# Expert biases loaded by a transfer of their own, and expert weights packed to 2,048 bytes a partition

**Trace summary.** The page is one execution under the profiler, slowest core; times in us unless marked ns, Lnnn a source line. Parts: engine busy times, 40 slices in busy tenths (PEclk is TensorE's granted clock), DMA queues, the critical chain, the costliest instruction groups (busy, mean ns, idle before and its releaser), DMA issues.

```text
span 381.8 us, 8569 instructions
## 1 busy us (share of the span) xinstructions
PE 338.2 (89%) x2076; PEld 280.1 (73%) x2076; DVE 299.2 (78%) x916; ACT 167.2 (44%) x275; POOL 224.1 (59%) x220
## 2 busy tenths in 40 slices
PE   5988899999999999999998997999999999999200
PEld 2335686886876867868868986799999999999200
DVE  3778889989899899899895765966777777777187
ACT  2566595574864854756633212212121221122272
POOL 4360003875857857848576573767777777777400
PEclk9999999999999999999999999999999999999855
DMA  8999896995995987969959968889999999996197
GB/s 303 364 426 407 337 368 231 357 415 229 415 407 233 419 339 299 420 234 402 409 235 394 377 212 249 227 248 318 289 298 303 290 302 280 293 295 182 38 387 263
DMA packets 45561, 119.28 MB, mean 312 GB/s; under 512 B 7641, under 2 KB 19566, under 8 KB 37346
## 3 DMA queue, kind: packets, MB, share of 16 engines
q1 hardware_dynamic: 29090, 97.21, 68.2%
q10 hardware_dynamic: 11520, 13.26, 11.6%
q0 software_dynamic: 4928, 8.54, 6.1%
HBM read 104.02 MB, written 16.65 MB: 316 GB/s over the span
## 4 chain that ended last, share of the span: by engine, by line
DVE 39%; PE 35%; DMA 11%; ACT 8%; issue 4%; SPq 2%; POOL 1%; POOLq 0%; ACTq 0%; DVEq 0%
DVE adj_low L792 20%; PE bank L1206 8%; PE bank L1087 6%; DMA adj_ring<-adj_t 6%; PE bank_pair L1220 5%; PE bank L1220 4%; DMA expert_answers<-adj_ring,ans 4%; ACT adj_high L652 3%; ACT payload L667 3%; PE bank L1200 2%; PE bank_pair L1217 2%; PE bank L1217 2%; DVE x_sb L1025 2%; DVE x_sb L803 2%; DVE adj_ring L828 2%
## 5 line engine op out<-in xcount | busy, mean ns | idle before, releaser
L792 DVE TENSOR_TENSOR adj_low<-adj_ring,adj_high 128x2048 fp32r<-128x2048 f32 x47 | 106.8, 2285 | 12.4 <-ACT adj_high L652 12.3
L589 POOL DMA_INDIRECT dispatched_rows<-payload,slot x64 | 93.5, 1460 | 31.5 <-issue 17.2
L652 ACT CAST adj_high<-adj_ring 128x2048 fp32r<-128x2048 f32 x47 | 89.5, 1906 | 45.1 <-DMA adj_ring<-adj_t 23.6
L594 POOL DMA_INDIRECT expert_answers<-adj_ring,ans x90 | 88.5, 983 | 30.3 <-issue 16.8
L1101 PE MATMUL bank<-adj_high,z_hi 128*128 128x512 f32 (+1 forms) x200 | 79.4, 401 | 0.8 <-ACT adj_high L652 0.8
L1102 PE MATMUL bank<-adj_high,z_lo 128*128 128x512 f32 (+1 forms) x200 | 74.7, 377 | 0.0
L1087 PE MATMUL bank<-adj_ring,z_sb 128*128 128x128 f32 (+2 forms) x240 | 63.5, 414 | 5.3 <-DVE z_sb L778 3.6
L987 DVE TENSOR_SCALAR adj_ring<-bank,adj_ring 128x128 f32<-128x128 f32 x184 | 56.0, 346 | 8.9 <-PE bank L1206 5.8
L1206 PE MATMUL bank<-xt_sb,adj_ring 128*128 128x128 f32 x368 | 56.2, 275 | 0.2 <-ACT xt_sb L679 0.2
L1087 PEld LDWEIGHTS bank<-adj_ring,z_sb 128*128 128x128 f32 x240 | 35.7, 191 | 26.1 <-issue 21.6
L1105 PE MATMUL bank<-adj_low,z_hi 128*128 128x512 f32 (+1 forms) x200 | 50.7, 378 | 0.2 <-DVE adj_low L792 0.2
(11 more groups left out here) (157 smaller groups left out, 419.9 us busy)
## 6 DMA issues: line engine op xcount, KB each, us to landing
adj_ring<-adj_t SPq DMA_DIRECT2D x64, 1024.0 KB, 8.7
adj_ring<-w_pack SPq DMA_DIRECT2D x52, 257.5 KB
adj_ring<-w_pack ACTq DMA_DIRECT2D x40, 257.5 KB
dispatched_rows<-pad_rows SPq DMA_DIRECT2D x8, 528.0 KB, 14.8
adj_ring<-expert_answers SPq DMA_DIRECT2D x8, 512.0 KB, 6.6
adj_ring<-dispatched_rows SPq DMA_DIRECT2D x52, 66.0 KB
adj_ring<-dispatched_rows ACTq DMA_DIRECT2D x40, 66.0 KB
out<-x_sb SPq DMA_DIRECT2D x8, 256.0 KB, 4.2
```

The costliest lines, as they stand in the source:

```text
L589: pool.indirect_dma_start(rows, bass.IndirectOffsetOnAxis(ap=slot[:, b, t, k:k + 1], axis=0), payload[:, b, t, k, :], None).then_inc(scatt ...
L594: pool.indirect_dma_start(y_tok, bass.IndirectOffsetOnAxis(ap=ans[:, s:s + 1], axis=0), y_sb[:, s, :], None, bounds_check=N * K - 1, oob_i ...
L652: nc.scalar.copy(high[:, m % PARTS], adj_sb[:, slot_of(g, k)]).then_inc(hi_ready, 1)
L792: v.tensor_tensor(low[:, m % PARTS], adj_sb[:, slot_of(g, k)], high[:, m % PARTS].bitcast(F32), ALU.subtract).then_inc(lo_ready, 1)
```

**Starting point.**

| what | value |
|---|---|
| time, median of 3 runs | 385.62 us |
| time of the profiled execution | 383.72 us |
| span of the profiled execution | 381.8 us |
| TensorE busy, share of the span | 338.2 us, 89% |
| VectorE busy | 299.2 us, 78% |
| GpSimd busy | 224.1 us, 59% |
| ScalarE busy | 167.2 us, 44% |
| bytes moved, packets | 119.28 MB, 45,561 |
| loads of packed weights | 52 by SyncE, 40 by ScalarE, 257.5 KB each |
| loads of rows | 52 by SyncE, 40 by ScalarE, 66.0 KB each |

**Task.**

```python
scale = jnp.reciprocal(jnp.sum(adj, axis=1) + beta)
agg = adj @ x + beta[:, None] * x
x = x + (scale[:, None] * agg @ kernel + bias)      # on the layer norm of x
...
logits = xf @ Wr + br
topk_logits, topk_idx = jax.lax.top_k(logits, TOP_K)  # TOP_K = 2
gates = jax.nn.softmax(topk_logits, axis=1)
...
for e in range(E):                                   # E = 64
    h = jax.nn.relu(xf @ W1[e] + b1[e])              # 128 -> 256
    y = h @ W2[e] + b2[e]                            # 256 -> 128
    out = out + combine[:, e:e + 1] * y
```

**Patch.** The packed weights of an expert lose their last three columns (two of b1, one of b2), so that a partition's part is 512 numbers, 2,048 bytes, in place of 515 numbers, 2,060 bytes. The slots of the weights, at the start of their buffer, then lie at multiples of 2,048 bytes from it. The three columns become an array and a buffer of their own, and each tile's load gets a third transfer of 128 times 12 bytes. The first reader of a slot waits for 48 in place of 32, since each transfer adds 16.

```diff
-B1_COL = H + HC * D
-B2_COL = B1_COL + HC
-WCOLS = B2_COL + 1
+WCOLS = H + HC * D
+BIASES = HC + 1
...
+        b_sb = in_ring(SLOTS * BIASES, "p (s c) -> p s c", s=SLOTS)
...
         def load_weights(eng, start, s):
             eng.dma_start(w_sb[:, s], w_pack[bass.ds(start // EXPERT_ROWS, 1)].rearrange("a p c -> (a p) c")).then_inc(tile_in[s], 16)
+            eng.dma_start(b_sb[:, s], b_pack[bass.ds(start // EXPERT_ROWS, 1)].rearrange("a p c -> (a p) c")).then_inc(tile_in[s], 16)
...
                     last = v.tensor_scalar(h_sb[:, s % DEEP, c, :], up_ps[s % 2][:, c * P:(c + 1) * P],
-                                           w_sb[:, s, B1_COL + c:B1_COL + c + 1], 0.0, ALU.add, ALU.max)
+                                           b_sb[:, s, c:c + 1], 0.0, ALU.add, ALU.max)
...
-                pe.wait_ge(tile_in[s], turn * 32 + 32)
+                pe.wait_ge(tile_in[s], turn * 48 + 48)
...
-                mm(y, w_sb[:, s, B2_COL:B2_COL + 1].to_broadcast([P, P]), ident[:], start=True, stop=False)
+                mm(y, b_sb[:, s, HC:BIASES].to_broadcast([P, P]), ident[:], start=True, stop=False)
...
-        "w_pack": np.concatenate([w1, w2, b1, b2], axis=2),
+        "w_pack": np.concatenate([w1, w2], axis=2), "b_pack": np.concatenate([b1, b2], axis=2),
```

More of the change, by code:

```diff
@@ L175, in after, with program @@
         self.eng.wait_ge(self.sem, self.n)
-def program(nc, x, adj_t, gnn_w, gnn_b, beta, wr, br, w_pack, out):
+def program(nc, x, adj_t, gnn_w, gnn_b, beta, wr, br, w_pack, b_pack, out):
     rows = nc.dram_tensor("dispatched_rows", [E * EXPERT_ROWS, ROW], F32).ap()
```

**Effect.** Slower: a run takes 5.8% more time than it did.

The changed kernel took 408.77 us (median of 4 runs, 405.43 to 409.96) against 385.97 us for the kernel before in the same comparison: a ratio of 1.0577, with a 95% interval of 1.0492 to 1.0662. It is slower by 22.8 us. The span of the profiled execution is 406.9 us, 25.1 us longer than before.

The account below looks back on a forecast made before the run. The prediction took TensorE and the DMA engines as both full in the expert stage, at about 1.22 us a tile. Small packets at 11 us, less a little for alignment, made plus 8 us: 394 us, range 384 to 412.

Parts of the forecast that it names:

- the engine time of the small packets: Expert stage: 144 more packets a tile cost 0.14 us at 16 ns or 0.55 at 61; 11 or 44 us over some 80 tiles.
- TensorE works without a gap where the change acts: Expert stage, about 240 to 353 us: TensorE busy 25.90 of 26.00 us, one tile in about 1.22 us.
- The DMA engines are busy for 0.97 of the stage, so the transfers have nothing to spare: Expert stage: loads take 1.10 us a tile, answers 0.11; together 1.21 us, nothing to spare.
- A small packet costs 16 ns of an engine, or 61 ns at most: Expert-stage loads: 16 ns a packet beyond its bytes' time, or 61 ns, the mean of the packets before the change.
- The additional issue, 0.34 us a tile, fits into the slack of SyncE and ScalarE: Queues of SyncE and ScalarE: issuing the third transfer, about 0.34 us a tile, fits into their slack.
- Aligned packets give a little back: Weight loads: packets of 2,048 bytes at multiples of 2,048 may give back a little of the lower, 11 us cost.
- The way to the other side: Expert stage: 0.97 counts waiting packets, aligned packets pay for small ones, answers land earlier, stalls go: 382 us; over 1% faster, 0.10.

**Why the prediction was wrong in size.**

The prediction was 394 us, with a range of 384 to 412; measured were 408.77 us. The time lies in the range and the direction held, but the slowdown forecast was 8 us and the one measured was 22.8 us. That the direction held is in part luck: the forecast rested on the engine time of the small packets, and nearly all of these packets, with a quarter of the additional issues, cost 2.65 us.

The main cause: **each tile's third transfer takes SyncE and ScalarE another 0.5 us to issue, and that lengthens the time for which a slot is away beyond what TensorE's order of work leaves.** The loads are issued four tiles in a row on each queue; the fourth tile's rows went out 6.07 us after the first weights in place of 4.08 us, and landed 5.04 us later in place of 3.61 us. The fourth slot was away for 7.6 us in place of 4.4 us, where TensorE had come back to it after 5.2 us. Of the 3.2 us on that way about 0.9 us had been spare; the rest lengthened each round of 8 tiles from 10.16 to 12.51 us. TensorE's matmuls waited 20.5 us for landed rows, where in the kernel before they waited for none. Without the third transfer after the first 8 tiles the kernel took 385.59 us.

Point by point:

- *TensorE works without a gap where the change acts.* Right for the kernel before: 25.90 of 26.00 us. After, it was 20.95 of 26.00 us.
- *The DMA engines are busy for 0.97 of the stage, so the transfers have nothing to spare.* As the price of the change this step failed. In the changed kernel the share fell to 0.83 to 0.90, so full engines are not what made it slow. A kernel with nearly the same small packets, but one bias transfer for four slots, put 12,241 more packets through than the kernel before and took 387.96 us, 2.65 us more, where this step and the next priced the small packets at 11 us or more. How near their limit the engines are at a share of 0.97 is not shown.
- *A small packet costs 16 ns of an engine, or 61 ns at most.* Too high: in the trace's packet records a packet of 12 bytes took 9 ns, as the 4-byte ones do. That is 0.08 us a tile over 16 engines in place of 0.14 us.
- *The additional issue, 0.34 us a tile, fits into the slack of SyncE and ScalarE.* This is the step that failed on the main cause: the issue was put at nothing. The instruction takes 0.33 us, and with what goes before it 0.5 us. Both queues do stand idle for part of a round; but the loads have a deadline, and the queue is idle only because it waits for the next slot to come free. With nearly all small packets taken out and the number of issues kept, the kernel still took 396.57 us, 11.4 us over the kernel before.
- *Aligned packets give a little back.* They give nothing: without the third transfer after the first 8 tiles the kernel took 385.59 us (ratio 1.0008, interval 0.9980 to 1.0035).
- *The way to the other side: the 0.97 only counts packets in flight.* It did not come about: the aligned packets took 84 ns in place of 85, and nothing was there to pay for the third transfer.

The two parts do not add: the issues without most small packets cost 11.4 us, the small packets with a quarter of the issues 2.65 us, both together 22.8 us. As long as the loads were early, a later landing cost nothing; once the issue has used up the 0.9 us, each further part of a microsecond is paid in every round. With the small packets the way from the first weights to the fourth landing is 1.2 us longer than with one packet a transfer (11.11 and 9.92 us), and so is the round (12.51 and 11.31 us). Of that, 0.9 us is in the landing, 5.04 us in place of 4.12; why it takes longer is not shown. That it is the slot's time away that decides, and not throughput, shows in the kernel with all transfers and packets and only TensorE's transposes moved behind the matmuls of their step: 395.37 us, 13.4 us less.

The Trainium skill's page "DMA: Bandwidth & Descriptors", in "Issuing engines are not separate DMA queues", says that issuing on several engines saves only the sequencer's time, "which is usually small relative to the DMA itself". Here it is not small: the three issues of a tile take 1.7 us, more than the 1.22 us in which TensorE works through it, and more than the 1.1 us for which a tile's packets took the 16 DMA engines before the change (an estimate from the load queues' 87.9% of 26 us and 20.8 tiles). The measurement decides.

**What to carry to other kernels.**

Where a few buffers go round, add up a buffer's way from free to filled (its turn in the queue, the issue of all its transfers, the landing) and hold it against the time until the consumer's next instruction that needs it, in the consumer's order; here the half microsecond to issue one more transfer for each tile counted, while the 12,241 further packets by themselves hardly did. A queue that idles for part of each round has no slack if it idles because it waits for the buffer. An additional small transfer issued once for four buffers cost 2.65 us in place of 22.8. Placing the instruction that waits for a load behind those that set buffers free gave 13.4 us back where loads came late; where they come early it was not tried.

**What the runs showed that was not expected.**

Packets cost less than their count suggests. With one bias transfer for four slots the 12,241 further packets, at 9 ns each, are 6.9 us of the 16 engines' time (an estimate), and the kernel took 2.65 us longer, while the DMA share from 260 to 286 us went from 0.97 to 1.00. The packet records, from 262 to 340 us (bytes of a packet, kernel, median ns):

```
bytes  kernel    ns
   4   before     9
  12   changed    9
 528   before    28
2048   changed   84
2060   before    85
```

In the changed kernel the bursts of the two queues overlap (SyncE's from 268.04 to 274.44 us, ScalarE's from 272.94 us), while before ScalarE's began at 275.83 us, after SyncE's had ended. In the overlap the DMA engines nearly ran dry: the DMA view of the changed kernel from 273.5 to 275.5 us, in slices of 0.05 us (busy tenths, then GB/s).

```profile
DMA  8976996767976955110111410200011412332634
GB/s 288 291 287 246 349 269 198 249 200 182 256 152 129 117 158 64 21 41 0 11 22 53 185 52 11 103 0 11 0 41 41 123 41 82 123 123 92 205 123 164
```

By 273.6 us four transfers had been begun since 272.94 us, two of them weights of 256 KB, and still the engines were at most 0.4 busy in every slice from 274.3 to 275.3 us. The first landing in SyncE's fourth slot came 3.4 us after the issue of its weights began (median), in its first slot 2.4 us. As the engines stood nearly idle, the delay seems to lie ahead of them. The Trainium skill's page "Perfetto Trace Analysis", in "DMA Instruction — HWDGE (DVE, Sync)", says that an issuing sequencer locks a descriptor generator that two sequencers share. The overlap would fit that, as would the 0.45 us that an unchanged transfer took to issue next to one with twice the packets. But ScalarE's issues in this overlap took 0.37 to 0.38 us in place of 0.34 us (one just behind it took 1.03 us), so little of the delay shows in the issues themselves; no run here isolated it.

A last point is the granted clock. Two further lines of the changed kernel's windows view, and below them the kernel before (the clock is the third number from the end):

```profile
252.00:264.00 12.00, 9.07 (x77) 8.70 (x77) 7.05 (x31) 1.77 (x7) 7.50 (x8) 0.99 0.84 237
264.00:268.00 4.00, 3.91 (x22) 3.92 (x23) 1.32 (x6) 0.27 (x1) 1.96 (x2) 0.59 0.76 214
```

```profile
264.00:268.00 4.00, 4.00 (x39) 4.00 (x38) 3.00 (x14) 0.80 (x3) 3.00 (x4) 1.00 1.03 310
```

After TensorE had been idle for 2.9 of 12 us, the clock was 0.59 of full for 4 us, so mostly at the lower of its two levels (1.2 GHz), where the kernel before had 1.00; TensorE was busy for 3.91 us of the 4, with 22 matmuls recorded (39 before). A wait for a load can so cost more than its own length; how much of the 22.8 us that is was not separated.
